# A four-layer graph network on one core: layer 1's linear, norm and transposes of a chunk spread over the next two chunks, and products that wait for the high part alone

**Profile.** How to read it: one execution, slowest core, us unless ns; L and a number is a source line. 1 busy time by engine, 2 the same in 40 slices (tenths; PEclk the granted TensorE clock), 3 DMA queues, 4 the chain that set the end, 5 groups by cost and what they waited for, 6 DMA issues and landing times.

```text
span 2248.5 us, 43499 instructions
## 1 busy us (share of the span) xinstructions
PE 2115.2 (94%) x14080; PEld 1494.3 (66%) x14080; DVE 1766.3 (79%) x3583; ACT 1345.7 (60%) x1651; POOL 672.8 (30%) x384
## 2 busy tenths in 40 slices
PE   8999887877999999999899999999999999999997
PEld 3444566665888888887666666666666666666664
DVE  5998866565888888887588887887878878788785
ACT  0000455454545454543478887887878878788786
POOL 1222210111000000001454554454544545445421
PEclk9999988888999999999999999999999999999999
DMA  9888776654777677764622222222222222212200
GB/s 367 317 299 291 256 275 219 246 214 187 265 259 271 252 263 259 271 251 134 217 93 90 89 65 72 71 71 87 67 72 70 70 87 68 79 62 70 87 12 5
DMA packets 104538, 365.27 MB, mean 162 GB/s; under 512 B 9088, under 2 KB 31104, under 8 KB 100352
## 3 DMA queue, kind: packets, MB, share of 16 engines
q1 hardware_dynamic: 103680, 362.20, 46.0%
q0 software_dynamic: 768, 2.10, 0.3%
HBM read 353.78 MB, written 10.49 MB: 162 GB/s over the span
## 4 chain that ended last, share of the span: by engine, by line
PE 81%; DVE 7%; issue 5%; ACT 4%; POOL 1%; DMA 1%; SPq 1%; DVEq 1%; ACTq 0%; POOLq 0%
PE turned L798 20%; PE sums L815 11%; PE pair L779 11%; PE pair L619 10%; PE turned L677 5%; PE turned L686 5%; PE sums L686 5%; PE pair L589 2%; PE pair L587 2%; PE pair L588 2%; DVE low L1240 2%; PE pair L615 2%; ACT high L897 2%; PE pair L616 2%; PE pair L617 2%
## 5 line engine op out<-in xcount | busy, mean ns | idle before, releaser
L798 PE MATMUL turned<-ident,score 128*128 128x128 f32 x4096 | 592.4, 280 | 1.8 <-ACT probt L1028 1.5
L798 PEld LDWEIGHTS turned<-ident,score 128*128 128x128 f32 x4096 | 463.0, 143 | 196.4 <-issue 106.5
L1019 ACT ACTIVATE score<-score,negmax 128x2048 f32<-128x2048 f32 x256 | 515.0, 2012 | 25.2 <-DVE negmax L1519 24.8
L1028 ACT COPY probt<-turned 128x512 f32<-128x512 f32 x704 | 397.2, 588 | 167.2 <-PE turned L798 164.6
L779 PE MATMUL pair<-keys,qs 128*128 128x512 f32 x1024 | 372.3, 445 | 28.7 <-DVE qmax L1469 25.0
L1469 DVE CUSTOM_DVE_ANT_0 score<-pair,mask 128x1024 f32<-128x1024 f32 x256 | 311.7, 1219 | 61.3 <-issue 41.5
L1469 DVE CUSTOM_DVE_ANT_0 score<-pair,xb 128x1024 f32<-128x1024 f32 x256 | 311.9, 1218 | 29.2 <-PE pair L779 17.5
L1070 POOL TENSOR_SCALAR var_e<-mv 128x2 f32<-128x2 f32 (+1 forms) x48 | 38.8, 807 | 982.3 <-DVE mv L1410 462.7
L815 PE MATMUL sums<-probt,xa 128*32 128x256 f32 x4096 | 300.2, 388 | 0.0
L1477 DVE COPY probt<-turned 128x512 f32<-128x512 f32 x320 | 219.6, 686 | 96.0 <-PE turned L798 94.9
L1128 POOL TENSOR_SCALAR mask<-rows 128x1024 bf16<-128x1024 f32 x64 | 232.8, 3637 | 110.7 <-DMA rows<-in_adj_rows 106.8
(11 more groups left out here) (139 smaller groups left out, 2795.7 us busy)
## 6 DMA issues: line engine op xcount, KB each, us to landing
raw<-in_adj_cols SPq DMA_DIRECT2D x128, 1024.0 KB, 4.9
rows<-in_adj_rows SPq DMA_DIRECT2D x32, 2048.0 KB, 7.7
cols<-in_adj_cols SPq DMA_DIRECT2D x128, 512.0 KB, 4.3
rows<-in_adj_rows SPq DMA_DIRECT2D x128, 512.0 KB, 4.5
qs<-q_dram SPq DMA_DIRECT2D x128, 64.0 KB
q_dram<-q_out SPq DMA_DIRECT2D x8, 512.0 KB, 4.2
rest_in<-rest_dram SPq DMA_DIRECT2D x16, 256.0 KB, 2.7
xa<-in_x SPq DMA_DIRECT2D x4, 512.0 KB, 10.7
```

What stands on the lines that cost most here:

```text
L798: mm = pe.transpose(turned[slot][:, m * P:(m + 1) * P], score[s % 2][:, t * P:(t + 1) * P], ident[:, :])
L1019: act.activation(score[s % 2][:, m], score[s % 2][:, m], ACT.Exp, bias=negmax3[:, s % 2:s % 2 + 1], accum_out=den3[:, h, half_, i:i + 1]). ...
L1028: act.copy(probt[:, 4 * q:4 * q + 4, i * P:(i + 1) * P], turned[take[s % STEPS, q][1] % 2][:, :].rearrange("p (m n) -> p m n", m=4))\
```

**Starting point.**

| | us |
|---|---|
| median of 3 runs (2248.32 to 2251.37) | 2250.86 |
| the profiled execution, its own time | 2250.53 |
| its span, first to last instruction | 2248.5 |
| from layer 0's last product to layer 1's last product | 242.80 to 521.25 |
| first score of layer 2 that needs layer 1's last chunk | 536.06 |

**Task.**

```python
x = _layernorm(x + _L0_gnn_ref(...))   # relu(inv_deg * (a*adj + (1-a)*I) @ x @ W.T + b)
x = _layernorm(x + _L1_gnn_ref(...))   # relu(adj @ (x @ kernel) + bias)
x = _layernorm(x + _L2_gnn_ref(...))   # adj-normalised diffusion + softmax(beta * cos(x, x) * adj) @ x
x = _layernorm(x + _L3_gnn_ref(...))   # 4-head attention masked by adj, gated skip
```

**Change tried.**

`aggregate` waits for a quad's high part, runs its eight products with it, then waits for the low part and runs the other four; before, it waited for the low part and ran all twelve, tile by tile. The steps 1 to 5 of chunk j-1 stay in chunk j, at partly other places; steps 6 to 9 go to chunk j+1. The ninth pass of the loops becomes straight code. The first three scores of layer 2 wait for six chunks' `xn_low` instead of seven.

```diff
                 if g in split_no:
-                    pe.wait_ge(low_done, split_no[g] + 1)
+                    pe.wait_ge(high_done, split_no[g] + 1)
                     if l == 1 and j == 0:
                         pe.wait_ge(x1_lo_done, q + 1)
...
+                    h = high[ring(split_no[g])]
+                    for m, t in enumerate(tiles):
+                        d = slice(t * D, (t + 1) * D)
+                        pe.matmul(o, x_hi[:, d], h[:, :, m, :], start=(t == 0), stop=False)
+                        pe.matmul(o, x_lo[:, d], h[:, :, m, :], start=False, stop=False)
+                    pe.wait_ge(low_done, split_no[g] + 1)
+                    for m, t in enumerate(tiles):
+                        d = slice(t * D, (t + 1) * D)
+                        mm = pe.matmul(o, x_hi[:, d], low[:, slot(g), :, m, :], start=False, stop=(t == NT - 1))
...
+            def turn_units(j):
+                wait(pe, lo_done, j)
+                pe.wait_ge(xn_done, CT * (j + 1))
+                for i in range(CT):
+                    mm = pe.transpose(turned[2][:, i * P:(i + 1) * P], xn[:, i * P:(i + 1) * P], ident[:, :])
+                mm.then_inc(xn_turn, 1)
...
-            for j in range(NC + 1):
+            for j in range(NC):
                 for q in range(NQD):
-                    if j < NC:
-                        aggregate(1, j, q)
+                    aggregate(1, j, q)
                     if q == 1:
                         if j == 0:
                             linear(0, NC - 1)
                         else:
                             linear(1, j - 1)
-                if j > 0:
-                    wait(pe, lo_done, j - 1)
-                    if j == NC:
-                        for u in range(EARLY2):
-                            scores2(0, 0, u, 0)
-                            scores2(0, 0, u, 1)
-                    pe.wait_ge(xn_done, CT * j)
...
+                    if q == 2 and j > 1:
+                        turn_units(j - 2)
+            linear(1, NC - 1)
+            turn_units(NC - 2)
+            pe.wait_ge(lo_done, 2 * EARLY2)
+            for u in range(EARLY2):
+                scores2(0, 0, u, 0)
+                scores2(0, 0, u, 1)
+            turn_units(NC - 1)
...
-                    if q == 3 and j > 0:
+                    split_high(1, j, q)
+                    if q == 1 and j > 1:
+                        squares(j - 2)
+                    if q == 2 and j > 0:
                         agg_evict(j - 1)
-                    if q == 6 and j > 0:
-                        squares(j - 1)
-                    if q == 7 and j > 0:
-                        unit_rows(j - 1)
-                    if j < NC:
-                        split_high(1, j, q)
-                if j > 0:
-                    xn_high(j - 1)
+                    if q == 3 and j > 1:
+                        unit_rows(j - 2)
+                    if q == 7 and j > 1:
+                        xn_high(j - 2)
+            squares(NC - 2)
+            unit_rows(NC - 2)
+            agg_evict(NC - 1)
+            xn_high(NC - 2)
+            squares(NC - 1)
+            unit_rows(NC - 1)
+            xn_high(NC - 1)
...
                         if q == 4:
                             linear_out(1, j - 1)
...
-                        if q == 5:
+                        if q == 6:
                             normed(1, j - 1)
...
+                    if q == 7 and j > 1:
+                        xn_low(j - 2)
+            linear_out(1, NC - 1)
+            xn_low(NC - 2)
+            quarter2(0, 0, 0)
+            normed(1, NC - 1)
+            chains[1].sync()
+            for u in range(1, EARLY2):
+                quarter2(0, 0, u)
+            xn_low(NC - 1)
```

More of the change, by code:

```diff
@@ L599, in aggregate @@
                     wait(pe, agg_out[l], j - 1)
+                tiles = [q * QT + m for m in range(QT)]
                 if g in split_no:
-                    pe.wait_ge(low_done, split_no[g] + 1)
+                    pe.wait_ge(high_done, split_no[g] + 1)
                     if l == 1 and j == 0:
@@ L658, in _ @@
                             linear(1, j - 1)
-                if j > 0:
-                    wait(pe, lo_done, j - 1)
-                    if j == NC:
-                        for u in range(EARLY2):
-                            scores2(0, 0, u, 0)
-                            scores2(0, 0, u, 1)
-                    pe.wait_ge(xn_done, CT * j)
-                    for i in range(CT):
-                        mm = pe.transpose(turned[2][:, i * P:(i + 1) * P], xn[:, i * P:(i + 1) * P], ident[:, :])
-                    mm.then_inc(xn_turn, 1)
+                    if q == 2 and j > 1:
[7 more added lines that the diff above has]
+            turn_units(NC - 1)
             def turn(r, slot, v, s, b):
@@ L1322, in _ @@
                         x1_low(j - 1)
-            for j in range(NC + 1):
+            for j in range(NC):
                 for q in range(NQD):
-                    if j < NC:
-                        split_low(1, j, q)
+                    split_low(1, j, q)
                     if j == 0:
@@ L1341, in _ @@
                             linear_out(1, j - 1)
-                            if j == NC:
-                                quarter2(0, 0, 0)
-                        if q == 5:
+                        if q == 6:
                             normed(1, j - 1)
[L1346 to L1351, removed]
+                    if q == 7 and j > 1:
[8 more added lines that the diff above has]
+            xn_low(NC - 1)
             dve.wait_ge(dis_done, 2)
```

**Outcome.** The edit saved 3.5% of the run time.

Times are medians on one chip: before 2251.11 us (4 runs, 2248.32 to 2251.37), changed 2172.67 us (4 runs, 2171.35 to 2176.87). The ratio is 0.9654, with a 95% interval of 0.9638 to 0.967: 78 us, or 3.5%, faster. Forecast was 2169, range 2162 to 2186. The profiled execution of the changed kernel took 2173.09 us with a span of 2171.1.

A forecast was written before the change was run, and what follows sets the result against it. The prediction held that layer 1's products stood in waits, with no engine full. From 2250.5 us, less 79.0 for waits and 4.2 in chunk 0, plus 1.5 for DMA or VectorE, it gave 2169, range 2162 to 2186.

The forecast's parts named there:

- The two stops: Layer 1, chunks 1 to 7: ScalarE's waits in squares and xn_hi, two per chunk, would go, saving 79.0 us.
- TensorE's work of 23.3 us as the period of a chunk: Layer 1, chunks 1 to 7: without waits, products, linear and transposes together fill 23.3 us of TensorE per chunk.
- DMA and VectorE's excess, +1.5: Layer 1, chunks 1 to 7: slower loads or VectorE's 0.3 us over TensorE per chunk add 1.5 us, bounds 0 to 2.8.
- the 162.6 of the sum: Layer 1, chunks 1 to 7: TensorE's work without waits in all seven chunks, 162.6 us, against 241.6 before.
- rival 1: Layer 1's chunks: DMA becomes the pace, 2175 to 2185 us; chance 0.15.
- In the steady chunks the low part is ready by then: worth nothing there: Layer 1 after chunk 0: starting products on the high part alone gains nothing; it pays in chunk 0.
- Rival 3: Layer 1's chunks: back-to-back low parts keep GpSimd's roots out; nothing, or about 37 us (2206); chance 0.11 with half-removed waits.
- Chunk 0, -4.2: Layer 1, chunk 0: first product and fifth quad start earlier on the high part, saving 4.2 us, bounds 2.3 and 4.8.
- The end, 0: Layer 1's last product to layer 2's first score needing chunk 7: no change, bounds -0.8 and +1 us.

**Why the prediction was right, and where it was wrong.**

**The two stops: right.** That the stage stood in waits, that squares and xn_hi held up the next high part, and that both waits go when the steps are asked for a chunk later: the waits after show it, and the kernel with the transposes alone shows what one stop is worth (24 us). Chunks 1 to 7 lost 78.3 us, against 79.0 less 1.5.

**TensorE's work of 23.3 us as the period of a chunk: right in size, half right in the engine.** The period is 23.2 us, and the kernel with a third of the products left out keeps it: VectorE, which the prediction called the closest second queue at 23.6, holds that pace by itself. It came out at 23.18, as its wait for GpSimd's root is 0.93 and not 1.25 us, and `normed` and xn_lo overlap their neighbours by a tenth of a microsecond each. TensorE's products ran at 0.2267 instead of 0.2287 us, so by the same sum it needs 23.1.

**DMA and VectorE's excess, +1.5: not needed.** The stage took 0.7 us more than the 162.6 of the sum, less than the stop in chunk 2 alone. ScalarE waited for a load once, 0.8 us, and the transfers reach 409 GB/s when asked; rival 1 is out. The trace before could have told: of the 40 slices of half a microsecond in the row of 280 to 300, 25 moved 401 to 442 GB/s, and the mean of 367 holds a dip to 107. The Trainium skill (DMA: Bandwidth & Descriptors, section Bandwidth) gives 341 GB/s for a transfer of 1 MB issued from GpSimd; the loads of 1,048,576 bytes here, issued by SyncE, ran at 409 GB/s, and the measurement decides.

**"In the steady chunks the low part is ready by then: worth nothing there": this step failed.** Without the new product order the same queue takes 23 us more. The low part itself is nearly ready, as the prediction said: with a turn for GpSimd the old order has 23.9 us a chunk. What it missed is that a few microseconds of phase between ScalarE and VectorE (which of the two queues is ahead, and by how much) decide whether the squares end ahead of `xn_lo` or inside a run of low parts, and in the second case GpSimd does not get in. Why the old order keeps the good phase in chunk 3 and loses it from chunk 4 on, no run shows.

**Rival 3, "GpSimd starves": dismissed on a row that did not carry it.** "At 504.07 GpSimd got its turn at the first end of a low part" is true of `var_e`, before and after. It is not true of `ssq`, which waited out runs of two, four and five low parts. In the changed kernel the rival came true once, in chunk 2, for about 1.5 us; with the old product order it came true in chunks 2 and 4 to 7, with `normed` one place later in chunks 2 to 7, and cost 18 and 15 to 17 us. The forecast of 2169 held because the phase happened to be good; in this respect it was luck. The rule that was weighed (the Trainium skill, SBUF — State Buffer, section Who interferes with whom) agrees in kind: `low` has two SBUF inputs and blocked GpSimd; where VectorE does `xn_lo`, with one input in PSUM, GpSimd got in. By the rule the blocked one waits until the instruction ahead of it ends; `ssq` at 297.70 was passed over at three such ends, and the measurement decides.

**Chunk 0, -4.2: -2.9 in these two traces, and not sized more closely.** VectorE, TensorE and ScalarE do there what was predicted (first product 243.79, which is 0.59 after layer 0's last one; before it was 2.92):

```profile
243.79 0.47 PE L610 MATMUL pair<-high,x_hi 128*128 128x512 f32 x1 [0.57 <-issue]
...
258.31 1.62 PE L615 MATMUL pair<-low,x_hi 128*128 128x512 f32 x4 [1.93 <-DVE low L1254]
263.12 0.80 PE L610 MATMUL pair<-high,x_hi 128*128 128x512 f32 x1 [3.19 <-ACT high L905]
263.71 0.63 PE L611 MATMUL pair<-high,x_lo 128*128 128x512 f32 x1
```

The fifth quad starts 19.92 us after layer 0's end, before 24.08: the 4.2 us are there. Then TensorE gives some back. It had stood 1.93 and 3.19 us within a few microseconds, and runs at half clock for the next 6 us (0.43 us a product, clock 0.51 from 263.12 to 269.20). Before, the same 49 instructions from the fifth quad to the chunk's end took 12.78 us at a clock of 0.87:

```profile
266.88:279.66 12.78, 12.78 (x49) 10.42 (x50) 12.68 (x12) 8.77 (x5) 1.20 (x1) 0.87 0.75 273
```

After, they take 13.98 us at 0.79:

```profile
263.12:277.10 13.98, 13.98 (x49) 11.39 (x50) 13.88 (x12) 11.09 (x6) 3.52 (x1) 0.79 0.60 214
```

That is 1.2 of the missing 1.3 us. But one trace of each kernel does not size the term so closely. Three kernels have the old product order in chunk 0 and the same steps there: the one before, the moved steps with the old order, and the same with GpSimd's turn. From layer 0's last product to chunk 0's eviction they took 36.9, 39.7 and 38.3 us. The five with the new order and the same steps in chunk 0 took 32.5 to 34.0. So the gain lies between 2.9 and 7.2 us, and 4.2 is inside that. The kernel that lets six high parts go ahead of `x1_high` has no stop there but the 1.93 us, and its chunk 0 is 5.0 us shorter.

**The end, 0: +0.75, inside its bounds.** The last eviction, on the chain, stands behind the unit rows of chunk 6, which wait for GpSimd:

```profile
440.36 1.28 ACT L927 ACTIVATE xn<-xa,ssq 128x128 f32<-128x128 f32 x4 [2.14 <-POOL ssq L1086]
441.55 0.56 ACT L914 COPY agg<-pair 128x512 f32<-128x512 f32 x1
```

Its products ended at 440.46, so the eviction came 1.1 us late.

**Layers 2 and 3, +2.6.** No edit touches them. From the last eviction of layer 1 to the end of the span the kernel before takes 1726.3 us, and the seven kernels here whose code behind that point is that of the change take between 1725.1 and 1731.6. So 2.6 us says nothing of the change.

**What to carry to other kernels.**

When waits are removed from hand-ordered queues, look at which small instruction needs a gap in a busy engine's queue to run at all. Here GpSimd's 0.24 us operation for the unit rows needed a place outside VectorE's runs of low parts, beside `xn_lo` or with VectorE idle, and taking away VectorE's idle time took that place away. Set the gap by hand: a wait of 1.25 us on VectorE gave back 15 to 18 us in the two kernels where GpSimd had been shut out in most chunks. And two parts of a change that look independent are best tried each alone: here the one decided the phase in which the other works.

**What the runs showed of the hardware that was not expected.**

- GpSimd's `ssq`, once shut out by VectorE's low parts, mostly stayed out to the end of the run: 3.98 us in a run of two, 7.37 to 9.57 us in runs of four and five, for 0.24 us of work. Once it got in sooner: with the old product order, asked for at 302.75, just before the second of five low parts ended, it took 4.73 us and ended with the fourth, with the fifth right behind. And in the kernel with `normed` one low part later, `var_e` (asked for 0.28 us after a low part began) and `rstd` (0.24 us after) got in at the next end, with another low part right behind. In its long waits to the end of a run, `ssq` had been asked for 0.5 to 3.8 us after the run began. Why the first are let in and the others not stays open; no run here tells it apart.
- Loads of 1 MB ran at 409 GB/s for 100 us at a DMA share of 1.03, with 11.2 us from issue to landing. At a share of 0.95 the changed kernel moved 354 GB/s. So at a share of 0.95 an eighth of the rate was still to be had.
